# Layer 1's skip product in f32 on four 64x64 quarters of the array, two chunks at a time

## The chip, the cores and the metric

The kernel runs on all 8 cores of one Trainium2 chip. Each core takes one of eight samples and the same weights; the cores exchange nothing. The time is that of the slowest core, in microseconds, measured on the device.

## What is computed

Two layers, each a group norm, a spectral convolution over the lowest 16 x 16 modes, a product over the 64 channels (the skip product), and a residual. The reference, cut to layer 1 and the last lines:

```python
# x: (8, 256, 256, 64) f32
def _L1_conv_ref(x, conv, skip_kernel, skip_bias):
    w = conv[0] + 1j * conv[1]
    x_ft = jnp.fft.rfftn(x, axes=(-3, -2))
    out_trunc = jnp.einsum('bxyi,xyio->bxyo', x_ft[..., :16, :16, :], w)
    out_ft = jnp.zeros(x_ft.shape[:-1] + (64,), dtype=x_ft.dtype)
    out_ft = out_ft.at[..., :16, :16, :].set(out_trunc)
    spectral = jnp.fft.irfftn(out_ft, s=spatial, axes=(-3, -2))
    return spectral + x @ skip_kernel + skip_bias

x = x + _L0_conv_ref(_gn(x), ...)    # silu(spectral + skip) inside
x = x + _L1_conv_ref(_gn(x), ...)
```

## The kernel before

**Stages.** A core runs, each in a block of its own with a barrier between: the first pass (layer 0's statistics and forward transform), layer 0's mixing (products mode by mode), layer 0's pass (which adds layer 0's result to x in SBUF, and takes layer 1's statistics and forward transform), layer 1's mixing, and layer 1's pass. The change is in the last one and at the end of the mixings. The group norm is folded into the weights: the skip weights are scaled by r, and a factor tau scales what is summed in PSUM, which itau takes out again.

**Layer 1's pass** (`layer1_pass`, L1100 to L1272). The sample is 64 chunks of [128, 512], a chunk being 4 blocks of 2 image columns x 64 channels on the partitions by 128 image rows. The engines' lists are written by hand over a common step t from -8 to 67. At step t TensorE

- transposes chunk t with four f32 matmuls into one of BT = 3 banks Tp (L1196);
- for chunk ch = t - 3 sums into one of BR = 3 banks Rp: Whi x Th (L1208), Wlo x Th (L1209), two spectral products of 256 columns with weights S16 [93, 128] (L1212), Whi x Tl (L1216). The weights are 128 x 128 with the 64 x 64 skip matrix twice on the diagonal, as an image column takes 64 partitions. Before it, it waits until the chunk three before has been drained from the bank;
- issues an S product where the table S_AT has one (L558): eight matmuls of 64 columns or four of 128 into one of 2 banks Sp. S_AT puts 8 of the 32 at steps -8 to -1 and the other 24 at steps 4 to 28 without 16. The first 16 are of 64 columns.

ScalarE at step t writes Th, the fp16 high half of q times the transposed chunk (L1233), drains odd chunks t - 4 to SBUF (L1240), and takes the high half Sh of the S product of step t (L566). VectorE at step t splits the S product of step t - 1 (L573: S16 from the bank and Sh), writes Tl, the low half of chunk t (L1263), and drains even chunks t - 4 (L1271). SyncE stores a unit of four chunks, 1 MB, from one of OU = 3 buffers `done` (L1176), the last two units chunk by chunk.

In front of the pass, the end of layer 1's mixing on VectorE: tau and itau (L726 to L728), the skip weights times tau (L729), their fp16 halves (L735, L736), and then the last row copies (L741, L743). `link` makes each wait for the one before it.

Of the kernel before, what the change touches and what calls it, by code (L numbers as in the profile page):

```python
# [130 lines left out]
def program(nc, x, xt, W0, b0, fw, conv, W1, b1, tab_d, tab_f32, tab_g, tab_join0, tab_join1, tab_r, out):  # L131
# [4 lines left out]
    with ctx:  # L136
# [24 lines left out]
        Whi = keep("Whi", [P, P], F16)  # L161
        Wlo = keep("Wlo", [P, P], F16)
# [419 lines left out]
        def mixing(layer, ahead, ahead_in):  # L582
# [4 lines left out]
            with ExitStack() as c:  # L587
# [5 lines left out]
                rq, norm = sb("rq", [P, 1]), sb("norm", [P, 1])  # L593
                wsq, wn = sb("wsq", [P, C]), sb("wn", [P, 1])
# [68 lines left out]
                def _(v):  # L663
# [31 lines left out]
                    v.wait_ge(norm_sems[layer][2], 2)  # L695
                    link(nc.vector.reciprocal(q[:, :], t1[:, :]))
                    link(nc.vector.tensor_scalar(q[:, :], q[:, :], XS, None, ALU.mult))
                    link(nc.vector.reciprocal(rq[:, :], q[:, :]))
                    if layer == 1:

                        link(nc.vector.tensor_tensor(Wt[:, :], ident[:, 0:C], ident[:, C:P], ALU.add))
                        link(nc.vector.tensor_scalar(Wt[:, :], Wt[:, :], rq[:, 0:1], None, ALU.mult))
                        link(nc.vector.tensor_tensor(rq[:, :], rq[:, :], r[:, :], ALU.mult))
                        link(nc.vector.scalar_tensor_tensor(out=Wt[:, :], in0=Wd[:, :], scalar=rq[:, 0:1], in1=Wt[:, :],
                                                            op0=ALU.mult, op1=ALU.add))
                    else:
                        link(nc.vector.tensor_scalar(Wt[:, :], Wd[:, :], r[:, 0:1], None, ALU.mult))
                    link(nc.vector.tensor_tensor(wsq[:, :], Wt[:, :], Wt[:, :], ALU.mult))
                    link(nc.vector.tensor_reduce(wn[:, :], wsq[:, :], AX.X, ALU.add))
                    link(nc.vector.tensor_tensor(bsq[:, :], beta[:, :], beta[:, :], ALU.mult))  # L710
                    link(nc.vector.tensor_reduce(bsum[:, :], bsq[:, :], AX.X, ALU.add))
                    link(nc.vector.tensor_tensor(wn[0:1, :], wn[0:1, :], bsum[:, :], ALU.add))
                    for weights in (Wskip,) if layer == 0 else (Whi, Wlo):
                        last = nc.vector.memset(weights[:, :], 0.0)
                    link(last)
# [6 lines left out]
                    link(nc.vector.tensor_tensor(norm[:, :], norm[:, :], wn[:, :], ALU.add), "norms")  # L722
# [399 lines left out]
        def layer1_pass():  # L1122
            KR = 31
            K3 = 3 * KR
            with ExitStack() as c:
# [14 lines left out]
                Th, Tl = sb("Th", [P, NT, CH], F16), sb("Tl", [P, NT, CH], F16)  # L1140
                done = [place.rearrange("p (k n) -> p k n", n=CH)
# [6 lines left out]
                tr_ready, th_ready, tl_ready = sem("turned_ready"), sem("high_ready"), sem("low_ready")  # L1148
                z_ready, out_act, out_dve = sem("sum_ready"), sem("out_by_act"), sem("out_by_dve")
# [3 lines left out]
                def by_act(ch):  # L1153
                    return ch % 2 == 1

                def wait_out(eng, end):
                    eng.wait_ge(out_act, end // 2)
                    eng.wait_ge(out_dve, end - end // 2)
# [3 lines left out]
                def _(sp):  # L1162
# [7 lines left out]
                    def store(u):  # L1170
                        to = out[UNITS // MSTEPS * COLUMNS1[u * UC // SCH] + u % HB].rearrange("p (k n) -> p k n", n=CH)

                        cuts = UC if u >= UNITS - 2 else 1
                        for k in range(0, UC, UC // cuts):
                            wait_out(sp, UC * u + k + UC // cuts)
                            sp.dma_start(to[:, k:k + UC // cuts], done[u % OU][:, k:k + UC // cuts]).then_inc(stored[u % OU], 16)  # L1176
# [4 lines left out]
                    for s in range(OU):  # L1181
                        last = sum(UC - 1 for u in (UNITS - 2, UNITS - 1) if u % OU == s)
                        sp.wait_ge(stored[s], 16 * (len(range(s, UNITS, OU)) + last))

                @block.tensor
                def _(pe):
                    for t in STEPS:
                        if 0 <= t < NCH:
                            st, k = t // SCH, t % SCH
                            if k == 0 and st >= SLOTS:  # L1190
# [9 lines left out]
                        if 0 <= ch < NCH:  # L1200
                            z, old = Rp[ch % BR], ch - BR
                            if old >= 0:

                                pe.wait_ge(*((out_act, old // 2 + 1) if by_act(old) else (out_dve, old // 2 + 1)))
                            if ch in S_NEEDED:
                                pe.wait_ge(s_done, S_NEEDED[ch])
                            pe.wait_ge(th_ready, ch + 1)
                            nc.tensor.matmul(z[:, :], Whi[:, :], Th[:, ch % NT, :], start=True, stop=False)  # L1208
                            nc.tensor.matmul(z[:, :], Wlo[:, :], Th[:, ch % NT, :], start=False, stop=False)  # L1209
                            for i in range(2):  # L1210
                                w0 = (MW * COLUMNS1[ch // SCH] + 4 * (ch % SCH) + 2 * i) % (W // 2)
                                nc.tensor.matmul(z[:, H * i:H * i + H],  # L1212
                                                 S16[0:K3, ch // HC, w0:w0 + 2, :].rearrange("p w c -> p (w c)"),
                                                 G16[0:K3, :], start=False, stop=False)
                            pe.wait_ge(tl_ready, ch + 1)
                            nc.tensor.matmul(z[:, :], Whi[:, :], Tl[:, ch % NT, :], start=False, stop=True).then_inc(z_ready, 1)  # L1216
# [9 lines left out]
                def _(act):  # L1226
                    rows_by_act(Qf, Q16, high, third)
                    for t in STEPS:
                        if 0 <= t < NCH:
                            act.wait_ge(tr_ready, t + 1)  # L1230

                            wait_past(act, z_ready, t - NT + 1)
                            nc.scalar.activation(Th[:, t % NT, :], Tp[t % BT][:, :], ACT.Copy, scale=q[:, 0:1]).then_inc(th_ready, 1)  # L1233
                        ch = t - LAG - 1
                        if 0 <= ch < NCH and by_act(ch):
                            u = ch // UC
                            act.wait_ge(z_ready, ch + 1)

                            wait_past(act, stored[u % OU], 16 * (u // OU))
                            nc.scalar.activation(done[u % OU][:, ch % UC, :], Rp[ch % BR][:, :], ACT.Copy, scale=itau[:, 0:1])\  # L1240
                                .then_inc(out_act, 1)
# [12 lines left out]
                def _(v):  # L1254
                    for t in range(-S_EARLY, NCH + LAG + 2):
# [5 lines left out]
                        if 0 <= t < NCH:  # L1261
# [81 lines left out]
```

## Time and profile before

| | |
|---|---|
| Time, median of 2 runs | 410.89 us (410.11 to 411.66) |
| The profiled execution | 409.05 us, of which the slowest core's span is 407.2 us |
| Spans of the eight cores | 396.0 to 407.2 us |
| TensorE busy (share of the span) | 318.7 us (78%) |
| VectorE | 256.9 us (63%) |
| ScalarE | 216.3 us (53%) |
| GpSimd | 88.8 us (22%) |
| DMA, mean over the span | 216 GB/s |

The profile is of one execution on its slowest core. An instruction group is named by its line (L1196), the tile that it writes and those it reads. A stretch's granted clock is 1.00 at 2.4 GHz and 0.50 at 1.2 GHz. PE is TensorE's matmuls and PEld its weight loads, DVE VectorE, ACT ScalarE, SP SyncE. A share of busy time is a mean over stages with different limits; layer 1's pass lies at about 300 to 407 us. A row's duration holds the way out of the pipeline, so that the next row begins before it ends; "x8" rows merge neighbours.

### The profile page before, as it was taken

The page shows a single profiled execution, that of the slowest core. Times are in us where ns is not written, and L with a number is a line of the kernel's source. Part 1 is how long each engine was busy: PE and PEld are TensorE (multiplying, and loading weights), DVE is VectorE, ACT ScalarE, POOL GpSimd, SP SyncE. Part 2 cuts the span into 40 slices and gives each one's busy share as a digit, 9 for nine tenths or more (in the row PEclk, how much of TensorE's full clock was granted, in tenths as well). Part 3 has the DMA queues.
Part 4 walks back from the last instruction along what each step waited for, and adds up shares of the span by engine and source line. Part 5 has one row for each costly group of instructions (what it writes and reads, how often), then busy time and mean ns, then how long its engine had stood idle before and what let it go on. Part 6 is the DMA issues. An engine that isn't in the chain of part 4 may idle for free. (4 is left out here: it accounts for less than half of the span.)

```text
span 407.2 us, 9165 instructions; the slowest of 8 cores (396.0 to 407.2 us)
## 1 busy us (share of the span) xinstructions
PE 318.7 (78%) x3636; PEld 231.8 (57%) x3636; DVE 256.9 (63%) x821; ACT 216.3 (53%) x362; POOL 88.8 (22%) x82
## 2 busy tenths in 40 slices
PE   0567688653672788999999999564839999999996
PEld 0114223443661486988778676254528777777773
DVE  0098399470000382358895998963179899987775
ACT  1124323531221563777866555634466899977774
POOL 0000000020000023778787799300020000000000
PEclk9999878958578655999999999878775999999999
DMA  7997999999849411577958653806000384444447
GB/s 201 313 342 240 317 328 351 341 334 314 324 153 319 179 53 52 165 269 241 361 193 271 262 176 137 314 11 219 3 2 0 106 307 208 193 171 193 196 196 295
DMA packets 15103, 88.06 MB, mean 216 GB/s; under 512 B 1780, under 2 KB 2388, under 8 KB 7892
## 3 DMA queue, kind: packets, MB, share of 16 engines
q1 hardware_dynamic: 15060, 87.47, 61.4%
q8 instruction: 29, 0.48, 0.5%
q14 instruction: 14, 0.11, 0.1%
HBM read 68.59 MB, written 18.87 MB: 215 GB/s over the span
## 5 line engine op out<-in xcount | busy, mean ns | idle before, releaser
L1093 POOL TENSOR_TENSOR tiles<-tiles,act_out 128x512 f32<-128x512 f32 x64 | 80.5, 1273 | 30.0 <-ACT act_out L1059 29.5
L986 PE MATMUL Rp<-Wskip,xts 128*128 128x128 f32 x512 | 74.1, 291 | 2.1 <-PEq L587 1.8
L986 PEld LDWEIGHTS Rp<-Wskip,xts 128*128 128x128 f32 x512 | 70.7, 204 | 8.2 <-ACT act_out L1059 2.9
L220 DVE BATCH_NORM_STATS2 bst<-tiles 128x6 f32<-128x64 f32 (+1 forms) x352 | 57.3, 241 | 7.6 <-POOL tiles L1093 7.6
L220 DVE BATCH_NORM_STATS2 rows<-tiles 128x6 f32<-128x256 f32 x128 | 42.3, 410 | 27.1 <-DMA tiles<-in_x 27.0
L1059 ACT ACTIVATE act_out<-Rp,itau 128x512 f32<-128x512 f32 x64 | 43.5, 683 | 21.8 <-PE Rp L998 20.7
L173 PE MATMUL Yp<-tiles,tab 128*64 128x512 f32 x128 | 35.7, 712 | 24.6 <-DMA Rt<-in_tab_r 13.3
L1263 DVE SCALAR_TENSOR_TENSOR Tl<-Tp,q,Th 128x512 f16<-128x512 f32 x64 | 47.4, 744 | 9.9 <-ACT Th L1233 9.8
L573 DVE TENSOR_TENSOR S<-Sp,Sh 99x512 f16<-99x512 f32 (+1 forms) x56 | 38.2, 683 | 22.2 <-ACT Sh L566 21.8
L1233 ACT ACTIVATE Th<-Tp,q 128x512 f16<-128x512 f32 x64 | 43.7, 684 | 13.3 <-PE Tp L1196 12.7
L566 ACT ACTIVATE Sh<-Sp,tab 99x512 f16<-99x512 f32 (+1 forms) x56 | 38.1, 685 | 9.3 <-PE Sp L558 7.3
L633 DVE COPY Ob_m<-Op_m 128x512 f32<-128x512 f32 x8 | 5.5, 691 | 55.2 <-PE Op_m L828 55.2
L1196 PE MATMUL Tp<-tab,tiles 128*128 128x128 f32 x256 | 40.2, 283 | 0.1
L173 PEld LDWEIGHTS Yp<-tiles,tab 128*64 128x64 f32 x128 | 10.1, 161 | 48.6 <-issue 18.9
L460 ACT ACTIVATE xts<-Yp 128x512 f32<-128x512 f32 x16 | 9.6, 597 | 49.2 <-PE Yp L173 49.2
L1196 PEld LDWEIGHTS Tp<-tab,tiles 128*128 128x128 f32 x256 | 31.4, 147 | 3.7 <-DVE Tl L1263 0.5
L558 PE MATMUL Sp<-D,rows 96*99 96x64 f16 (+3 forms) x320 | 26.8, 225 | 6.5 <-DVE rows L539 6.5
L558 PEld LDWEIGHTS Sp<-D,rows 96*99 96x99 f16 (+1 forms) x320 | 25.4, 140 | 9.9 <-DVE rows L539 7.3
L530 POOL COPY rows<-rows 32x528 f16<-32x528 f16 (+1 forms) x6 | 5.3, 904 | 100.0 <-ACT rows L521 100.0
L998 PE MATMUL Rp<-S,G 99*128 99x512 f16 x64 | 25.1, 398 | 1.5 <-DVE S L573 1.5
L1208 PE MATMUL Rp<-Th,Whi 128*128 128x512 f16 x64 | 24.5, 383 | 0.1
L1212 PE MATMUL Rp<-G,S 93*128 93x256 f16 x128 | 24.5, 272 | 0.0
(179 smaller groups left out, 434.6 us busy)
## 6 DMA issues: line engine op xcount, KB each, us to landing
tiles<-in_x SPq DMA_DIRECT2D x11, 2048.0 KB, 17.8
xts<-in_xt SPq DMA_DIRECT2D x32, 512.0 KB, 4.9
out<-xts SPq DMA_DIRECT2D x10, 1024.0 KB, 4.4
tiles<-in_fw SPq DMA_DIRECT2D x4, 2048.0 KB, 16.9
more_weights_ahead<-in_fw SPq DMA_DIRECT2D x3, 2048.0 KB, 33.1
S<-in_conv SPq DMA_DIRECT2D x6, 1024.0 KB, 7.1
out<-rows SPq DMA_DIRECT2D x4, 1024.0 KB, 3.9
xts<-in_fw SPq DMA_DIRECT2D x1, 2048.0 KB, 13.3
```

The source lines that it names most:

```text
L173: last = nc.tensor.matmul(bank[rows * t:rows * t + rows, :], Fh[:, hb, 0:rows], tile[:, hb].rearrange("p (w c) -> p w c", c=C)[:, wide * j ...
L220: return nc.vector.bn_stats(bst[:, st, g, :], tiles.rearrange("p t b (w c) -> p (t b w) c", c=C)[:, :, 2 * g:2 * g + 2])
L558: last = nc.tensor.matmul(bank[0:K3, width * u:width * u + width], Q16[:, o0 + u].rearrange("p a k -> p (a k)"), D16[:, P * half + w0:P * ...
L566: return nc.scalar.activation(Sh[0:K3, n % 2, :].rearrange("p (w o) -> p w o", o=o), bank[0:K3, :].rearrange("p (o w) -> p w o", o=o), ACT ...
L573: return nc.vector.tensor_tensor(S16[0:K3, half, w0:w0 + width, o0:o0 + o], bank[0:K3, :].rearrange("p (o w) -> p w o", o=o), Sh[0:K3, n % ...
L986: last = nc.tensor.matmul(Rp[ch % BR][:, P * i:P * i + P], xts[:, u % XT, P * wp:P * wp + P], Wskip[:, :], start=i == 0, stop=False)
L998: nc.tensor.matmul(Rp[t % BR][:, :], G16[0:K3, P * hb:P * hb + P], S16[0:K3, t // HC, w0:w0 + 8, :].rearrange("p w c -> p (w c)"), start=F ...
L1059: nc.scalar.activation(act_out[:, ch % AO, :], Rp[ch % BR][:, :], ACT.Silu, scale=itau[:, 0:1])\
L1093: nc.gpsimd.tensor_tensor(chunk(ch), chunk(ch), act_out[:, ch % AO, :], ALU.add).then_inc(x1_ready, 1)
L1196: last = nc.tensor.transpose(Tp[t % BT][:, P * i:P * i + P], tiles[:, SLOT1[st], hb, P * wp:P * wp + P], ident)
L1233: nc.scalar.activation(Th[:, t % NT, :], Tp[t % BT][:, :], ACT.Copy, scale=q[:, 0:1]).then_inc(th_ready, 1)
L1263: nc.vector.scalar_tensor_tensor(out=Tl[:, t % NT, :], in0=Tp[t % BT][:, :], scalar=q[:, 0:1], in1=Th[:, t % NT, :], op0=ALU.mult, op1=ALU ...
```

## The change

The transposed chunk is kept in f32 (T), copied from PSUM by VectorE for even chunks and by ScalarE for odd ones; Th, Tl, Whi and Wlo are gone. Chunks are summed two at a time, into two banks: one for the odd image columns, one for the even ones, each with chunk ch on partitions 0 to 63 and chunk ch + 1 on 64 to 127. The weights are the 64 x 64 matrix, once on partitions 0 to 63 and once on 64 to 127. At odd steps t TensorE issues for the pair ch = t - 3 eight spectral matmuls of 64 weight columns and then four f32 skip matmuls of [64, 64] by [64, 512], one on each quarter of the array. VectorE drains the even half of a pair and ScalarE the odd half. BT, BR, NT, OU, LAG stay 3, 3, 5, 3, 3. A unit is stored by two DMAs of 64 partitions each. `place(t)` orders the chunks of a unit 0, 2, 1, 3. In the mixings the factor q, the norm of the weights and the fp16 split are left out. The core of the diff:

```diff
@@ mixing, VectorE
-                    link(nc.vector.reciprocal(q[:, :], t1[:, :]))
-                    link(nc.vector.tensor_scalar(q[:, :], q[:, :], XS, None, ALU.mult))
-                    link(nc.vector.reciprocal(rq[:, :], q[:, :]))
...
-                    link(nc.vector.tensor_scalar(Wt[:, :], Wt[:, :], tau[:, 0:1], None, ALU.mult))
-
-                    halves = [slice(0, C), slice(C, P)]
                     if layer == 0:
-                        link([nc.vector.tensor_copy(Wskip[h, h], Wt[h]) for h in halves][-1])
+                        link([nc.vector.tensor_scalar(Wskip[h, h], Wt[h], tau[h, 0:1], None, ALU.mult)
+                              for h in (slice(0, C), slice(C, P))][-1])
                     else:
-                        link([nc.vector.tensor_copy(Whi[h, h], Wt[h]) for h in halves][-1])
-                        link([nc.vector.tensor_tensor(Wlo[h, h], Wt[h], Whi[h, h], ALU.subtract) for h in halves][-1])
+                        link(nc.vector.tensor_scalar(Wskip[:, 0:C], Wt[:, :], tau[:, 0:1], None, ALU.mult))
@@ layer1_pass
+                def put_out(odd, pair):
+
+                    u = pair // 2
+                    to, bank = done[u % OU][:, odd, pair % 2], Rp[(2 * pair + odd) % BR][:, :]
+                    if odd:
+                        return nc.scalar.activation(to, bank, ACT.Copy, scale=itau[:, 0:1])
+                    return nc.vector.tensor_scalar(to, bank, itau[:, 0:1], None, ALU.mult)
@@ SyncE
-                            wait_out(sp, UC * u + k + UC // cuts)
-                            sp.dma_start(to[:, k:k + UC // cuts], done[u % OU][:, k:k + UC // cuts]).then_inc(stored[u % OU], 16)
+                            sp.wait_ge(out_dve, 2 * u + ks.stop)
+                            sp.wait_ge(out_act, 2 * u + ks.stop)
+                            for s in range(2):
+                                sp.dma_start(to[s][:, :, ks], done[u % OU][C * s:C * s + C, :, ks]).then_inc(stored[u % OU], 16)
@@ TensorE
-                            wait_past(pe, tl_ready, t - BT + 1)
+                            if t >= BT:
+
+                                pe.wait_ge(turned_by(t - BT), (t - BT) // 2 + 1)
...
+                        if 0 <= ch < NCH and ch % 2 == 0:
+                            sums = [Rp[(ch + odd) % BR] for odd in range(2)]
+
+                            if ch + 1 >= BR:
+                                pe.wait_ge(out_act, (ch - 2) // 2)
+                                pe.wait_ge(out_dve, ch // 2)
                             if ch in S_NEEDED:
                                 pe.wait_ge(s_done, S_NEEDED[ch])
...
+                            for odd in range(2):
+                                for i in range(2):
+                                    for s in range(2):
+                                        w = (MW * COLUMNS1[ch // SCH] + 4 * (place(ch + s) % SCH) + 2 * i + odd) % (W // 2)
+                                        nc.tensor.matmul(sums[odd][C * s:C * s + C, H * i:H * i + H],
+                                                         S16[0:K3, ch // HC, w, :], G16[0:K3, :], start=i == 0, stop=False)
+                            pe.wait_ge(t_dve, ch // 2 + 1)
+                            pe.wait_ge(t_act, ch // 2 + 1)
+                            for s in range(2):
+                                for odd in range(2):
+                                    last = nc.tensor.matmul(sums[odd][C * s:C * s + C, :], Wskip[C * odd:C * odd + C, 0:C],
+                                                            T[C * odd:C * odd + C, (ch + s) % NT, :], start=False, stop=True)
+                                    if s == 1:
+                                        last.then_inc(z_ready, 1)
@@ VectorE
                             s_split(s_bank(Sp, Rp[1:], n), K3, Sh, S16, n).then_inc(s_done, 1)
...
+                        if 0 <= ch < NCH and ch % 2 == 0:
                             u = ch // UC
                             v.wait_ge(z_ready, ch + 1)
...
+                            wait_past(v, stored[u % OU], 32 * (u // OU))
+                            put_out(0, ch // 2).then_inc(out_dve, 1)
+                        if 0 <= t < NCH and t % 2 == 0:
+                            v.wait_ge(tr_ready, t + 1)
+
+                            wait_past(v, z_ready, (t - NT) // 2 * 2 + 2)
+                            nc.vector.tensor_copy(T[:, t % NT, :], Tp[t % BT][:, :]).then_inc(t_dve, 1)
```

## Rows read from the trace of the kernel before

**Rows 1.** Windows over layer 1's pass: stretch, its us, busy us of each engine, clock, DMA.
```profile
310.00:314.50 4.50, 4.37 (x22) 3.64 (x21) 4.04 (x6) 3.56 (x7) 0.00 (x0) 0.50 0.00 0
314.50:317.19 2.69, 2.69 (x26) 2.09 (x25) 1.51 (x3) 1.32 (x3) 0.00 (x0) 1.00 0.00 0
317.19:328.97 11.78, 11.78 (x121) 9.19 (x119) 11.29 (x18) 10.64 (x19) 0.00 (x0) 1.00 0.51 184
328.97:354.90 25.93, 25.93 (x220) 19.68 (x217) 25.82 (x41) 24.57 (x42) 0.00 (x0) 1.00 0.53 213
354.90:399.58 44.68, 44.59 (x308) 32.46 (x306) 36.13 (x54) 33.44 (x52) 0.00 (x0) 1.00 0.50 209
```

**Rows 2.** Chain of waits in layer 1's pass: start us, us, what.
```profile
316.55 0.34 PE Sp L558 x8
...
346.89 0.60 DVE S L573
...
349.40 0.66 DVE rows L1271
...
357.06 0.22 PE Rp L1212 x2
357.50 0.44 PE Tp L1196 x4
```

**Rows 3.** Timeline of TensorE, tiles of the array: start us, us, instructions [idle before].
```profile
20.04 3.65 PE L173 MATMUL Yp<-tiles,tab 128*64 128x512 f32 x16 [1.01 <-DMA tiles<-in_x]
...
174.40 0.52 PE L558 MATMUL Sp<-D,rows 96*99 96x64 f16 x8
174.85 1.07 PE L173 MATMUL Fp<-tiles,tab 128*32 128x512 f32 x8
175.85 0.39 PE L998 MATMUL Rp<-S,G 99*128 99x512 f16 x1
...
269.18 1.53 PE L212 MATMUL Fp<-Rt,Xall 128*64 128x128 f32 x16
```

**Rows 4.** Timeline around S products and the head of the pass.
```profile
310.91 0.68 ACT L566 ACTIVATE Sh<-Rp,tab 93x512 f16<-93x512 f32 x1 [0.22 <-DVE S L573]
...
311.62 0.69 DVE L573 TENSOR_TENSOR S<-Rp,Sh 93x512 f16<-93x512 f32 x1 [0.21 <-ACT Sh L566]
...
313.02 0.72 PEld L1196 LDWEIGHTS Tp<-tab,tiles 128*128 128x128 f32 x4 [0.53 <-DVE Tl L1263]
...
316.38 0.50 PE L558 MATMUL Sp<-D,rows 96*93 96x64 f16 x8
...
316.93 0.68 ACT L566 ACTIVATE Sh<-Sp,tab 93x512 f16<-93x512 f32 x1 [0.53 <-PE Sp L558]
...
354.23 0.39 PE L558 MATMUL Sp<-D,rows 96*93 96x128 f16 x4
```

**Rows 5.** Timeline of the last us.
```profile
395.85 0.33 SPq L1176 DMA_DIRECT2D out<-xts  x1
...
399.87 0.74 DVE L1271 TENSOR_SCALAR rows<-Rp,itau 128x512 f32<-128x512 f32 x1
...
400.66 0.10 PEld L1208 LDWEIGHTS Rp<-Th,Whi 128*128 128x128 f16 x1 [0.44 <-DVE rows L1271]
...
403.49 0.69 ACT L1240 ACTIVATE xts<-Rp,itau 128x512 f32<-128x512 f32 x1 [1.05 <-PE Rp L1216]
```

**Rows 6.** L633, VectorE copying 512 f32 columns from PSUM: ns min/median/max.
```profile
L633 DVE COPY Ob_m<-Op_m x8: 691/691/692, 95.7 to 293.3; 128x512 f32<-128x512 f32 x8
```

**Rows 7.** Timeline of the end of layer 1's mixing.
```profile
297.06 0.25 DVE L729 TENSOR_SCALAR Wt_m<-Wt_m,tau 128x64 f32<-128x64 f32 x1
...
298.26 0.86 DVE L741 COPY rows<-Jp_m 32x256 f32<-32x256 f32 x2
```

**Rows 8.** DMA issues at 357 to 399 us: count, KB each, median us to landing.
```profile
out<-xts SPq DMA_DIRECT2D x6, 1024.0 KB, 4.3
```

**Rows 9.** A window of the first pass, columns as in rows 1.
```profile
23.70:29.60 5.90, 3.65 (x16) 1.06 (x16) 5.90 (x20) 1.20 (x2) 0.00 (x0) 1.00 1.00 333
```

More of the change, by code:

```diff
@@ L692, in _ @@
                             link(last, f"modes{a}")
-                    v.wait_ge(norm_sems[layer][2], 2)
-                    link(nc.vector.reciprocal(q[:, :], t1[:, :]))
-                    link(nc.vector.tensor_scalar(q[:, :], q[:, :], XS, None, ALU.mult))
-                    link(nc.vector.reciprocal(rq[:, :], q[:, :]))
                     if layer == 1:
                         link(nc.vector.tensor_tensor(Wt[:, :], ident[:, 0:C], ident[:, C:P], ALU.add))
-                        link(nc.vector.tensor_scalar(Wt[:, :], Wt[:, :], rq[:, 0:1], None, ALU.mult))
-                        link(nc.vector.tensor_tensor(rq[:, :], rq[:, :], r[:, :], ALU.mult))
-                        link(nc.vector.scalar_tensor_tensor(out=Wt[:, :], in0=Wd[:, :], scalar=rq[:, 0:1], in1=Wt[:, :],
+                        link(nc.vector.scalar_tensor_tensor(out=Wt[:, :], in0=Wd[:, :], scalar=r[:, 0:1], in1=Wt[:, :],
                                                             op0=ALU.mult, op1=ALU.add))
@@ L707, in _ @@
                         link(nc.vector.tensor_scalar(Wt[:, :], Wd[:, :], r[:, 0:1], None, ALU.mult))
-                    link(nc.vector.tensor_tensor(wsq[:, :], Wt[:, :], Wt[:, :], ALU.mult))
-                    link(nc.vector.tensor_reduce(wn[:, :], wsq[:, :], AX.X, ALU.add))
                     link(nc.vector.tensor_tensor(bsq[:, :], beta[:, :], beta[:, :], ALU.mult))
                     link(nc.vector.tensor_reduce(bsum[:, :], bsq[:, :], AX.X, ALU.add))
[L712 to L715, printed above, removed]
+                    if layer == 0:
+                        link(nc.vector.memset(Wskip[:, :], 0.0))
                     for _ in bring_out(v, nc.vector.tensor_copy, 1, out_v):
@@ L721, in _ @@
                     link(nc.vector.tensor_reduce(norm[:, :], squares[:, :], AX.X, ALU.add))
-                    link(nc.vector.tensor_tensor(norm[:, :], norm[:, :], wn[:, :], ALU.add), "norms")
+                    link(nc.vector.tensor_tensor(norm[0:1, :], norm[0:1, :], bsum[:, :], ALU.add), "norms")
                     v.wait_ge(pe_s, 1)
@@ L1170, in store @@
                     def store(u):
-                        to = out[UNITS // MSTEPS * COLUMNS1[u * UC // SCH] + u % HB].rearrange("p (k n) -> p k n", n=CH)
-                        cuts = UC if u >= UNITS - 2 else 1
-                        for k in range(0, UC, UC // cuts):
-                            wait_out(sp, UC * u + k + UC // cuts)
-                            sp.dma_start(to[:, k:k + UC // cuts], done[u % OU][:, k:k + UC // cuts]).then_inc(stored[u % OU], 16)
+                        to = out[UNITS // MSTEPS * COLUMNS1[u * UC // SCH] + u % HB]\
+                            .rearrange("(odd c) (s k n) -> s c odd k n", odd=2, s=2, k=2)
+                        for ks in (slice(0, 1), slice(1, 2)) if u >= UNITS - 2 else (slice(0, 2),):
+                            sp.wait_ge(out_dve, 2 * u + ks.stop)
+                            sp.wait_ge(out_act, 2 * u + ks.stop)
+                            for s in range(2):
+                                sp.dma_start(to[s][:, :, ks], done[u % OU][C * s:C * s + C, :, ks]).then_inc(stored[u % OU], 16)
                     todo = [(SCH * (SLOT1.index(SLOT1[st]) + 1), load, st) for st in range(SLOTS, MSTEPS)]
@@ L1181, in _ @@
                     for s in range(OU):
-                        last = sum(UC - 1 for u in (UNITS - 2, UNITS - 1) if u % OU == s)
-                        sp.wait_ge(stored[s], 16 * (len(range(s, UNITS, OU)) + last))
+                        last = sum(2 for u in (UNITS - 2, UNITS - 1) if u % OU == s)
+                        sp.wait_ge(stored[s], 16 * (2 * len(range(s, UNITS, OU)) + last))
                 @block.tensor
@@ L1205, in _ @@
                             if ch in S_NEEDED:
                                 pe.wait_ge(s_done, S_NEEDED[ch])
[L1207 to L1214, printed above, removed]
```

56 lines of the change are left out of this document (18 added, 38 removed).

## The prediction

> **What bounds the kernel now.** I read the windows over layer 1's pass first [rows 1]. The windows at 317.19, 328.97, 354.90 and 399.58 us are cut where chunks 2, 9, 26 and 60 begin their skip product, so 7, 17 and 34 chunks lie between them: 1.68, 1.53 and 1.31 us a chunk. TensorE is busy the whole of each; VectorE is busy 25.82 of 25.93 us in the second and far less in the third. The chain of waits says the same in pieces [rows 2]. In the first stretch it runs over TensorE alone: four transposes 0.44 us, each fp16 product of 512 columns 0.22, the two spectral products together 0.22, and 0.34 for an S product of eight matmuls. After the S products end it is TensorE again: 0.44 + 4 x 0.22 = 1.31. In between it runs over VectorE (S split 0.60, drain 0.66), but TensorE's own sum there, 1.31 + 0.22 for an S product of four wide matmuls, is 1.53 as well: both are full. So a pair of chunks costs 3.36, 3.07 and 2.61 us, and three fp16 products, 1.31 us a pair, are what the change replaces.
>
> **What the new skip product costs.** In f32 every matmul is two records (the transform at L173 has 128 records in the first pass, for 64 calls). The nearest rows are L173's [rows 3]: 16 records of 512 columns on two column halves took 3.65 us, eight groups of two at 0.43; and 8 records on four column strips took 1.07 us to their end, and 1.00 until the next kind of matmul began, where one after the other they would be 3.4. So column tiles run side by side. The change needs four quarters, two of which lie above each other (rows 0-63 and 64-127 of the same columns, into two banks), and no row of this trace shows two row halves at once. The bounds are 1.00 us a pair (all four at once) and 1.86 (the row halves one after the other: two more groups of 0.43). I take 1.00, the row with four tiles.
>
> The spectral products become eight matmuls of 64 columns, in twos on the column halves. Sixteen records of that shape at L212 took 1.53 us [rows 3], part of it at the lower clock: at most 0.19 for two, of 128 columns in f32, and every one has weights of its own. Eight in twos of 256 fp16 columns stream the 0.44 us a pair that they take now; the upper bound is one after the other, 0.87.
>
> Leaving the full array for tiles has a price. L173's four tiles started 0.45 us after the first of eight S matmuls [rows 3] where 0.34 is usual [rows 2]: 0.10. And 1.00 us for two groups of 0.43 leaves 0.14, of which about 0.10 is the way back. A pair now switches three times: full to column halves, to quarters, and back. The last is in the 1.00. The first and second add 0.10 each. The Trainium skill (TensorEngine Tiling (Array Packing), Key Properties) speaks against this change in so many words: changing the tiling mode drains TensorE. The trace agrees, with the 0.10 above. Without that rule and those gaps the sum below would be some 8.4 us lower (three times 0.10 in 20 cycles, twice in 12), which is +0.7 us.
>
> So a steady pair on TensorE is 1.00 + 0.87 (eight transposes) + 0.10 + 0.44 + 0.10 = 2.50 us, where it was 2.61: 0.11 us gained, not the half microsecond that 1.31 against 0.85 promises.
>
> **What the new waits cost.** There are still three Rp banks, but a pair needs two at once. Pair p's odd bank is pair p-1's even bank, so its first spectral matmul now waits until VectorE has drained the even half of the pair just before it; behind this wait stand the spectral and skip products, the next S product and the next transposes, and ScalarE and VectorE wait for those. Before, a chunk waited for the drain three chunks back.
>
> Without S products this is hidden: from the skip's first record, sum ready at 1.07, +0.04, drain 0.74, +0.06 = 1.91, while TensorE is busy with the eight transposes until 1.00 + 0.87 + 0.10 = 1.97. The cover is 0.06 us.
>
> With S products it is not. In VectorE's list, step t first splits the S product of step t-1 and then drains pair t-4; and TensorE issues the S product of step t-1 right after pair t-4. So the chain of a cycle, from the skip's first record, is: S product starts 1.00; its eight matmuls 0.50 [rows 4]; to ScalarE 0.04; ScalarE's Sh to VectorE's start 0.71 [rows 4]; the split 0.60 to the next operation [rows 2]; the drain 0.74, to TensorE 0.06 [rows 5]; eight spectral matmuls 0.44; switch 0.10. Sum 4.19 us. With the wide S products (0.39 for 0.50 [rows 4]) it is 4.08. TensorE's own work in such a cycle is 3.18 and 2.93 (1.00 + two S products of 0.34 or 0.22 + 0.87 + 0.20 + 0.44, less rounding). S products are issued at steps 4 to 28 without 16; the odd steps 5 to 27 are the ones that follow a pair, 12 cycles, 4 of them narrow: 4 x 4.19 + 8 x 4.08 = 49.4 us. Now the same steps are the stretch from 317.19 to 354.90, 37.7 us. That is the loss, 11.7 us.
>
> Taken off: the low-half operation and one fp16 high half become plain f32 copies, 0.69 on VectorE [rows 6] and about the same on ScalarE, one of either a pair. VectorE and ScalarE then have under 3 us a pair; they cost nothing here.
>
> **The ends.** At the end of layer 1's mixing VectorE ran L729 0.25, two casts and two subtractions, then the last row copies, 297.06 to 298.26 [rows 7]. One tensor_scalar of L729's shape remains, 0.25 + 0.04, and ScalarE's pass begins 0.9 us earlier. The links removed at the mixings' start (L696 to L712, about 2 us) gain nothing: VectorE's next operations wait for mode products that wait for weights. In layer 0 the saved link lies before a wait for the joined rows.
>
> The head: the transposes of step 3 start at 313.02 [rows 4] as now, since the same split and VectorE's first copy precede them; at the lower clock 0.85, half the spectral work at 0.43, the clock rises near 314.5 [rows 1], the rest 0.22 and switches: first skip record at 314.8. One cycle with the S product of step 4, 1.00 + 0.44 + 0.34 + 0.44 + 0.10 + 0.44 + 0.10 = 2.86: 317.7. Then 49.4: 367.1. Then 18 cycles, 17 of 2.50 and one without transposes bound by its bank (1.91 + 0.44 + 0.10): 412.0. Sum ready 413.1, drained 413.8. The last store's end came 3.0 us after ScalarE's last drain ended at 404.18 [rows 5]; now two stores of half the partitions are issued one behind the other, 0.33 for an issue [rows 5] and about 0.4 until the second is out: 417.2. Less 0.9: 416.3, against 407.2. That is +9.1 us. Stores in between are two instead of one a unit, in 4 KB pieces; SP is idle then, 1 MB lands in 4.3 us [rows 8], and a buffer is wanted again 7 us or more after its store; uncovered they would add to each unit what they are longer.
>
> Against the profiled execution, 409.05 us, the sum is 418.2. The runs' median, 410.89, is 1.8 above that execution, so the measured time should be near **420.0 us**.
>
> **Rivals.**
> *The bank chain doesn't decide (0.14), the other side.* Place: the wait ahead of the spectral matmuls at steps 7 to 29. TensorE is ready for them 2.66 us after the skip's first record (2.41 with a wide S product); my chain frees the bank at 3.65 and 3.54. If the drain came by 2.66 and 2.41, the 12 cycles take 4 x 3.18 + 8 x 2.93 = 36.2, 13.2 less: 406.8 us. It is no change from the point where the drain comes 0.76 us sooner than I sum. For it: VectorE and ScalarE lose work, and each row I add is short. Against it: the order in both lists is fixed.
> *Row halves one after the other (0.10).* 0.86 us more in each of 32 pairs, 27.4: 447 us. For it: no row shows row halves together. The Trainium skill (TensorEngine Tiling (Array Packing), Restrictions and Gotchas) lets row tiles run together if they write different banks, and sees a conflict where they share one. These write different banks; no row here shows either case.
> *The clock falls where TensorE waits (0.06).* Each of the 12 cycles leaves it idle for about 1.1 us. At the lower level the chain's TensorE parts double, about 1.85 a cycle, 22 us: 442. Against it: in the first pass TensorE worked 3.65 of 5.90 us, with gaps of 2.2, and was granted 1.00 [rows 9].
> *Something else (0.06)*, spread over the three verdicts.
>
> **How the numbers follow.** The forecast (0.64) has a range of its own of 416 to 424: 0.05 us on a cycle step is 1.6 us over 32 pairs. About 2% is what a measurement can tell from no change, and 2% is 8.2 us, so of the 0.64 I give 0.39 to slower and 0.25 to within. Slower: 0.39 + 0.10 + 0.06 + 0.02 = 0.57. Within 2%: 0.25 + 0.12 (most of the first rival) + 0.02 = 0.39. Faster: 0.04. The range 405 to 424 takes in the forecast and the first rival and leaves out the two dear ones and some of the rest, about 0.2.
>
> **What would show it.** In the profile after: skip groups of four records 7 ns apart and two groups 0.45 us apart (right), or two and two (row halves serial); pairs 4.1 to 4.2 us apart while S products run and 2.50 after; the wait of the spectral matmuls for VectorE's drain about 12 times, near 1.1 us each, where no such wait is long now; granted clock 1.00 from 315 us on. Pairs under 3.3 us in the S stretch would make the prediction wrong.

## The result, and the profile after

The changed kernel takes 424.22 us (median of 11 runs, lowest 421.87) beside 409.86 for the kernel before (median of 10): ratio 1.0329 [1.0288, 1.037], some 14 us slower. Some executions of these kernels run with a lower granted clock on one die or on both (one of the 11 took 453.2 us, at a mean clock of 0.76 to 0.78 on every core), and the ratios leave them out. The profiled execution took 423.04 us with a span of 421.2 us on core 2, so its span grew by 14.0 us, where the prediction had 9.1.

The windows over layer 1's pass in the changed kernel are cut at skip groups (L1214 now), so that the first holds the 12 cycles with S products, and the second 18 pairs. The columns are those of [rows 1].

```profile
316.67:368.04 51.37, 38.13 (x410) 23.50 (x408) 29.86 (x48) 27.46 (x48) 0.00 (x0) 1.00 0.60 161
368.04:414.84 46.80, 45.85 (x426) 24.78 (x425) 24.15 (x36) 22.60 (x35) 0.00 (x0) 1.00 0.81 200
```

The first stretch was 37.7 us long before, with TensorE busy throughout [rows 1]. Now it takes 51.37 us, and TensorE is busy for 38.13 of them: 13.2 us stand open, and VectorE and ScalarE are far from full (29.86 and 27.46). No engine is the bound; a chain of waits is. The second stretch costs 2.60 us a pair, which is 2.63 in the last window of [rows 1] (44.68 over 17). The granted clock is 1.00 in both.

One cycle of the first stretch, in the timeline of the changed kernel (L1214 skip, L556 S product, L1192 transposes, L564 Sh on ScalarE, L571 split and L1150 drain on VectorE, L1208 spectral):

```profile
325.39 1.09 PE L1214 MATMUL Rp<-T,Wskip 64*64 64x512 f32 x8
...
326.41 0.54 PE L556 MATMUL Sp<-D,rows 96*93 96x64 f16 x8
...
326.99 0.68 ACT L564 ACTIVATE Sh<-Sp,tab 93x512 f16<-93x512 f32 x1 [2.05 <-PE Sp L556]
...
327.71 0.69 DVE L571 TENSOR_TENSOR S<-Sp,Sh 93x512 f16<-93x512 f32 x1 [1.82 <-ACT Sh L564]
...
328.32 0.74 DVE L1150 TENSOR_SCALAR xts<-Rp,itau 128x512 f32<-128x512 f32 x1
...
329.20 0.63 PE L1208 MATMUL Rp<-G,S 93*64 93x256 f16 x8 [0.97 <-DVE xts L1150]
...
329.76 0.21 PEld L1214 LDWEIGHTS Rp<-T,Wskip 64*64 64x64 f32 x8 [0.20 <-DVE T L1271]
```

The sums of the pair at 325.39 lie in their banks soon after 326.4, yet VectorE drains the even half at 328.32 only: in its list the split at 327.71 stands ahead, and that one waits for ScalarE's Sh, which waits for the S product at 326.41. TensorE's next spectral matmuls stand until the drain has ended. The cycle is 4.37 us. The waits from 313.5 to 416 us (engine and line, what it waited for: us in total, times, longest) count it:

```profile
ACT Sh L564 <- PE Sp L556: 23.7, 13, 2.5
DVE S L571 <- ACT Sh L564: 21.8, 13, 2.3
...
PE Rp L1208 <- DVE xts L1150: 8.6, 8, 1.4
...
PE Rp L1208 <- DVE rows L1150: 4.5, 4, 1.1
...
PE Rp L1208 <- ACT xts L1149: 1.1, 1, 1.1
```

The last three are TensorE's waits for the bank: 13 of them, 14.2 us together. One, 0.95 us before the last pair at 414.28, lies behind the S products. The other 12, one a cycle, are the 13.2 us that stand open in the first stretch. The profile puts one of them, at 346.25 us, down to ScalarE's drain, but that had ended by 345.35; VectorE's ended at 346.16.

A steady pair in the same timeline:

```profile
388.85 1.09 PE L1214 MATMUL Rp<-T,Wskip 64*64 64x512 f32 x8
...
389.87 1.09 PE L1192 MATMUL Tp<-tab,tiles 128*128 128x128 f32 x8
389.99 0.75 DVE L1150 TENSOR_SCALAR xts<-Rp,itau 128x512 f32<-128x512 f32 x1 [1.25 <-PE Rp L1214]
...
390.89 0.63 PE L1208 MATMUL Rp<-G,S 93*64 93x256 f16 x8
```

Eight f32 records of 512 columns are done in 1.02 us. The records of the first group start at 388.845, 388.852, 388.858 and 388.865, those of the second 0.48 us later: four records, one on each quarter, begin within 0.02 us. In the other pairs the steps between them are 6 to 8 ns too.

At the end of the mixing the chain is shorter, as the timeline from L708 (L721 before the change) to the pass's first operation on ScalarE shows:

```profile
294.67 0.16 DVE L708 TENSOR_REDUCE norm_m<-squares_m 128x1 f32<-128x8 f32 x1 [0.79 <-ACT rows L742]
...
296.91 0.25 DVE L720 TENSOR_SCALAR Wskip<-Wt_m,tau 128x64 f32<-128x64 f32 x1
...
298.73 3.43 ACT L519 ACTIVATE rows<-rows,tau 32x496 f16<-32x496 f32 x5 [0.95 <-PEq L585]
```

That is 4.06 us, against 5.09 before (294.82 to 299.91 there). The end of the kernel is longer. The timeline's last rows:

```profile
414.84 1.09 PE L1214 MATMUL Rp<-T,Wskip 64*64 64x512 f32 x8
415.98 0.75 DVE L1150 TENSOR_SCALAR xts<-Rp,itau 128x512 f32<-128x512 f32 x1 [1.84 <-PE Rp L1214]
416.02 0.69 ACT L1149 ACTIVATE xts<-Rp,itau 128x512 f32<-128x512 f32 x1 [1.91 <-PE Rp L1214]
416.78 1.25 SPq L1170 DMA_DIRECT2D out<-xts  x2
```

From the last drain's end, 416.73, to the end of the span it is 4.5 us. Before it was 3.0 [rows 5].

### The profile page after: what moved, and what is told of

It is laid out like the page before. It is cut to its first block and busy times, and to the rows that moved or that the text cites. A ratio compares the mean times of both kernels' runs of the same rounds, so it can differ in the third digit from the quotient of the medians.

```text
span 421.2 us, 9473 instructions; the slowest of 8 cores (412.7 to 421.2 us)
## 1 busy us (share of the span) xinstructions
PE 318.6 (76%) x3828; PEld 217.4 (52%) x3828; DVE 230.7 (55%) x768; ACT 195.4 (46%) x330; POOL 88.7 (21%) x82
## 5 line engine op out<-in xcount | busy, mean ns | idle before, releaser
L571 DVE TENSOR_TENSOR S<-Sp,Sh 99x512 f16<-99x512 f32 (+1 forms) x56 | 38.3, 683 | 42.8 <-ACT Sh L564 42.7
L171 PE MATMUL Yp<-tiles,tab 128*64 128x512 f32 x128 | 34.2, 683 | 23.8 <-DMA Rt<-in_tab_r 13.2
L564 ACT ACTIVATE Sh<-Sp,tab 99x512 f16<-99x512 f32 (+1 forms) x56 | 38.1, 684 | 30.2 <-PE Sp L556 28.8
L1192 PE MATMUL Tp<-tab,tiles 128*128 128x128 f32 x256 | 38.4, 288 | 0.1
L1192 PEld LDWEIGHTS Tp<-tab,tiles 128*128 128x128 f32 x256 | 28.8, 146 | 15.1 <-ACT T L1234 12.2
L1214 PE MATMUL Rp<-T,Wskip 64*64 64x512 f32 x256 | 34.9, 615 | 0.0
L556 PEld LDWEIGHTS Sp<-D,rows 96*99 96x99 f16 (+1 forms) x320 | 24.3, 141 | 15.6 <-DVE S L571 8.9
L1208 PE MATMUL Rp<-G,S 93*64 93x256 f16 x256 | 20.4, 280 | 14.2 <-DVE xts L1150 8.6
L556 PE MATMUL Sp<-D,rows 96*99 96x64 f16 (+3 forms) x320 | 27.3, 227 | 5.0 <-DVE rows L537 5.0
L1150 DVE TENSOR_SCALAR xts<-Rp,itau 128x512 f32<-128x512 f32 x22 | 16.4, 746 | 18.7 <-PE Rp L1214 18.7
L742 ACT ACTIVATE rows<-Ob_m 128x512 bf16<-128x512 f32 x16 | 10.1, 630 | 27.6 <-DVE Ob_m L630 27.4
```

Of the source, the lines that this page charges most:

```text
L171: last = nc.tensor.matmul(bank[rows * t:rows * t + rows, :], Fh[:, hb, 0:rows], tile[:, hb].rearrange("p (w c) -> p w c", c=C)[:, wide * j ...
L556: last = nc.tensor.matmul(bank[0:K3, width * u:width * u + width], Q16[:, o0 + u].rearrange("p a k -> p (a k)"), D16[:, P * half + w0:P * ...
L564: return nc.scalar.activation(Sh[0:K3, n % 2, :].rearrange("p (w o) -> p w o", o=o), bank[0:K3, :].rearrange("p (o w) -> p w o", o=o), ACT ...
L571: return nc.vector.tensor_tensor(S16[0:K3, half, w0:w0 + width, o0:o0 + o], bank[0:K3, :].rearrange("p (o w) -> p w o", o=o), Sh[0:K3, n % ...
L1150: return nc.vector.tensor_scalar(to, bank, itau[:, 0:1], None, ALU.mult)
L1192: last = nc.tensor.transpose(Tp[t % BT][:, P * i:P * i + P], tiles[:, SLOT1[st], hb, P * wp:P * wp + P], ident)
```

## Experiments

Stretches below are read as above: the 12 cycles with S products, from the second skip group on, and the pairs behind them. An interval in brackets is the 95% one.

| Kernel | 12 cycles, us | steady pair, us | median, us | ratio to before |
|---|---|---|---|---|
| before | 37.7 | 2.63 | 409.86 | 1 |
| changed | 51.37 | 2.60 | 424.22 | 1.0329 [1.0288, 1.037] |
| drain ahead of the split | 37.30 | 2.60 | 411.44 | 1.0037 [0.9993, 1.0081] |
| four Rp banks | 37.6 | 2.60 | 413.38 | 1.0061 [1.0037, 1.0086] |
| S product ahead of the pair | 37.0 | 2.60 | 413.44 (one run) | |
| whole-array spectral | 51.02 | 2.56 | 423.42 | 1.032 [1.0283, 1.0356] |
| one store | 51.4 | 2.60 | 423.71 | 1.0339 [1.0307, 1.0372] |
| drain first, spectral, one store | 35.86 | 2.565 | 407.29 | 0.993 [0.9904, 0.9956] |
| four banks, spectral | 36.66 | 2.48 | 410.71 | 1.0011 [0.9982, 1.0041] |
| all four edits | 35.86 | 2.48 | 406.89 | 0.9915 [0.9886, 0.9945] |

Ratios are against the kernel before on the same chip. Medians of different rows come from different chips and are compared through their ratios.

### VectorE drains before it splits

The order of two blocks in VectorE's list, and nothing else:

```diff
-                        if t - 1 in S_AT:
-                            ...
-                            s_split(s_bank(Sp, Rp[1:], n), K3, Sh, S16, n).then_inc(s_done, 1)
                         ch = t - LAG - 1
                         if 0 <= ch < NCH and ch % 2 == 0:
                             ...
                             put_out(0, ch // 2).then_inc(out_dve, 1)
+                        if t - 1 in S_AT:
+                            ...
+                            s_split(s_bank(Sp, Rp[1:], n), K3, Sh, S16, n).then_inc(s_done, 1)
```

> The changed kernel with one swap in VectorE's list: in a step it drains the even half of the pair before it splits the S product. Theory (bank chain through the split): the 12 pair cycles with S products fall from 4.36 and 4.25 us to TensorE's own work, 2.60 + two S products of 0.34 or 0.22, so 3.29 and 3.04; 4 x 1.07 + 8 x 1.20 = 13.9 us less, and the kernel stands within 1% of the one before the change; pairs after the S products stay at 2.60. Rival (the f32 quarters or VectorE and ScalarE themselves are the bound there): the order alone moves the cycles by under 0.3 us each, under 4 us in all. Rival (clock): no change of the order matters, as the clock is the same.

Windows of this kernel, and a cycle in its timeline:

```profile
322.36:359.66 37.30, 37.30 (x411) 23.17 (x410) 30.40 (x47) 26.64 (x47) 0.00 (x0) 1.00 0.75 210
359.66:406.45 46.79, 45.84 (x426) 24.78 (x424) 24.68 (x37) 23.32 (x37) 0.00 (x0) 1.00 0.86 210
```

```profile
336.56 0.42 PE L556 MATMUL Sp<-D,rows 96*93 96x128 f16 x4
336.68 0.75 DVE L1150 TENSOR_SCALAR rows<-Rp,itau 128x512 f32<-128x512 f32 x1
...
337.74 0.69 DVE L571 TENSOR_TENSOR S<-Sp,Sh 93x512 f16<-93x512 f32 x1 [0.30 <-ACT Sh L564]
338.03 0.63 PE L1208 MATMUL Rp<-G,S 93*64 93x256 f16 x8
```

The drain starts at 336.68, 0.12 us after the S product, and the spectral matmuls follow at 338.03, where the second half of the transposes leaves the array to them. TensorE is busy for all of the 37.30 us; before this edit the same work took 51.37. The 14.1 us are the whole of the change's loss, and one ordering takes them away.

### Four banks for the sums

```diff
-                BT, BR, NT, OU, LAG = 3, 3, 5, 3, 3
+                BT, BR, NT, OU, LAG = 2, 4, 5, 3, 3
-                            if ch + 1 >= BR:
+                            if ch >= BR:
                                 pe.wait_ge(out_act, (ch - 2) // 2)
-                                pe.wait_ge(out_dve, ch // 2)
+                                pe.wait_ge(out_dve, (ch - 2) // 2)
```

> The changed kernel with four banks for the sums and two for the transposes (three and three), so that a pair waits for the drain of the pair before the last. Theory (bank chain): the S cycles fall to about 3.29 and 3.04 us as with the swapped order, 13.9 us less; steady pairs stay at 2.60, as only 0.06 to 0.1 us of drain stood near the path there. Rival (two transpose banks are too few): T waits for the copy of the chunk two before, and steady pairs grow past 2.60, by up to 0.6 us for a copy not hidden, which gives back 18 x 0.6 = 11 us. Rival (VectorE's order itself, not the bank): no gain.

The bank comes from the transposes, which have two now. The 12 cycles take 37.6 us with VectorE's list untouched: the wait needs both the late drain and the shared bank. A steady pair still takes 2.60 us, though the drain of the pair before no longer stands in front of its spectral matmuls. TensorE in the steady stretch:

```profile
386.76 1.09 PE L1192 MATMUL Tp<-tab,tiles 128*128 128x128 f32 x8
386.88 0.75 DVE L1150 TENSOR_SCALAR xts<-Rp,itau 128x512 f32<-128x512 f32 x1 [1.25 <-PE Rp L1214]
...
387.78 0.63 PE L1208 MATMUL Rp<-G,S 93*64 93x256 f16 x8
```

So the 1.02 us from the transposes to the spectral matmuls is TensorE's own.

The two transpose banks do cost something at the head of the pass. The third chunk's transposes wait there for VectorE to empty a bank. TensorE in the changed kernel, where the four chunks' transposes follow each other, and then in this one:

```profile
308.91 3.98 PE L1192 MATMUL Tp<-tab,tiles 128*128 128x128 f32 x16
```

```profile
311.97 1.97 PE L1192 MATMUL Tp<-tab,tiles 128*128 128x128 f32 x8 [0.92 <-DVE T L1271]
...
314.86 1.99 PE L1214 MATMUL Rp<-T,Wskip 64*64 64x512 f32 x8
```

From ScalarE's first operation of the pass (298.73 and 298.91) it is 15.0 us to the first skip group in the changed kernel and 15.9 here. The granted clock is 0.50 until 313.5 us there and until 318.3 here, so that the skip group at 314.86 takes 1.92 us instead of 1.02, and the second group begins at 316.67 there and at 319.40 here: 17.9 and 20.5 us from ScalarE's first operation. All eight cores of this kernel have the wait and 19.6 to 20.5 us; the changed kernel has 17.2 to 17.9 on seven cores and 19.9 on one. So some 2 us are lost at the head: 0.9 of them are the wait, and the rest is the later rise of the clock. That the wait delays the rise isn't shown, since three cores of the kernel with the drain ahead of the split have 19.8 to 19.9 us with three transpose banks.

### The S product ahead of the pair

```diff
+                        if t in S_AT:
+                            ...
+                            s_product(s_bank(Sp, Rp[1:], n), Q16, n, S_OPS[n][0]).then_inc(s_ready, 1)
                         ch = t - LAG
                         if 0 <= ch < NCH and ch % 2 == 0:
                             ...
-                        if t in S_AT:
-                            ...
```

> The changed kernel with TensorE issuing the S product of a step before that step's pair instead of behind it. Theory (bank chain through the split): the S product, Sh and the split now run beside the pair's own 1.6 us, the drain follows the sum at once, and the S cycles fall to near 3.3 and 3.05 us, 13 to 14 us less. Rival (ScalarE and VectorE too loaded with S products for a 3.3 us cycle): cycles stay above 3.8 us, under 6 us less.

The cycles are 3.32 us with narrow S products and 3.06 with wide ones. It is the third way to break the chain, this time at its start, and in the one execution it takes away the same 14 us (51.37 to 37.0).

### Half of the quarters

This kernel leaves out the skip product of the odd image columns, which are rows 64 to 127 of the array.

```diff
...
-                                for odd in range(2):
+                                for odd in range(1):
                                     last = nc.tensor.matmul(sums[odd][C * s:C * s + C, :], ...)
...
-                                        last.then_inc(z_ready, 1)
+                                        last.then_inc(z_ready, 2)
```

> The changed kernel without the skip matmuls of the odd image columns (rows 64 to 127 of the array), so that half of the skip product is left out. If the four quarters run side by side, the time stays within 1 us and the pairs at 2.60 and 4.25 to 4.36 us. If the row halves take turns, each pair is 0.86 us shorter, 27 us in all.

On a core at full clock the time of the skip product stays what it was, with four records in place of eight:

```profile
388.41 1.07 PE L1214 MATMUL Rp<-T,Wskip 64*64 64x512 f32 x4
389.42 1.09 PE L1192 MATMUL Tp<-tab,tiles 128*128 128x128 f32 x8
```

The cycles are 4.35 and 4.23 us and the pairs 2.59: the rows 64 to 127 cost no time, and the row halves do not take turns. Not expected was the total, 461.89 us in the one execution. The windows of core 0 and core 2 over the same 20 us:

```profile
380.00:400.00 20.00, 20.00 (x156) 10.66 (x155) 10.09 (x16) 9.71 (x16) 0.00 (x0) 1.00 0.84 204
...
380.00:400.00 20.00, 20.00 (x86) 10.09 (x86) 6.41 (x9) 5.16 (x9) 0.00 (x0) 0.50 0.43 105
```

On core 2 the granted clock is 0.50 from 370.4 us to the end, though TensorE is busy through these 20 us on both cores, and a pair takes 4.79 us there. In the profiled execution of the changed kernel it is 1.00 on every core all through these stretches. That the idle quarters brought it down isn't shown: this is one execution, and in one of the changed kernel's, the 453.2 us above, the clock was low as well, with all four quarters in use.

### Spectral products on the whole array

With the table's columns in another order the weights of a pair's two chunks lie side by side, and four matmuls of 128 weight columns replace eight of 64. Layer 0's pass reads the same table with a stride for it; the stretches compared here lie behind that pass.

```diff
-                                    for s in range(2):
-                                        w = (... + 4 * (place(ch + s) % SCH) + 2 * i + odd) % (W // 2)
-                                        nc.tensor.matmul(sums[odd][C * s:C * s + C, H * i:H * i + H],
-                                                         S16[0:K3, ch // HC, w, :], G16[0:K3, :], ...)
+                                    w = (... + 4 * (place(ch) % SCH) + 2 * i + odd) % (W // 2)
+                                    w = w // 16 * 16 + w % 8 * 2
+                                    nc.tensor.matmul(sums[odd][:, H * i:H * i + H],
+                                                     S16[0:K3, ch // HC, w:w + 2, :].rearrange("p w c -> p (w c)"),
+                                                     G16[0:K3, :], start=i == 0, stop=False)
```

> The changed kernel with the spectral products of a pair as four matmuls of 128 weight columns on the whole array, in place of eight on its column halves. The table of the inverse transform has its image columns in another order, so that columns w and w + 8 stand side by side in S16; all sums are the same. Theory (a switch of tiling costs TensorE about 0.09 us and the first weight load behind it): the switch between transposes and spectral products goes, 0.20 us from the last transpose to the first spectral matmul becomes 0.11, and the group itself 0.53 for 0.56, so steady pairs fall from 2.60 to 2.47 or 2.50 and S cycles from 4.36 and 4.25 by 0.03 (there the switch is hidden by the wait): 2 to 3 us less in all. Rival (the slots are paced by the weight loads and not by the tiling): no change, under 0.5 us.

A miss: 2.56 us a pair, where 2.47 to 2.50 was expected.

```profile
389.73 1.09 PE L1217 MATMUL Rp<-T,Wskip 64*64 64x512 f32 x8
390.75 1.09 PE L1194 MATMUL Tp<-tab,tiles 128*128 128x128 f32 x8
390.87 0.75 DVE L1152 TENSOR_SCALAR xts<-Rp,itau 128x512 f32<-128x512 f32 x1 [1.22 <-PE Rp L1217]
...
391.77 0.49 PE L1210 MATMUL Rp<-G,S 93*128 93x256 f16 x3
```

The drain ends at 391.62 and the spectral matmuls start 0.15 us later, at 391.77, 2.04 us after the skip product, as in the changed kernel. Two things end at that point, TensorE's own work and the bank. This edit takes one of them away and the four banks took the other; neither alone shows a gain there. The 0.04 us come from the way into the skip product, which is shorter now.

### Both of them

> The changed kernel with four banks for the sums and the spectral products on the whole array. With three banks the whole-array products left 0.20 us between the last transpose and the first spectral matmul, and steady pairs at 2.56. Theory (there the switch is gone and the bank takes its place: the drain's end plus 0.15 us is just when they start): with four banks the gap is 0.11 and steady pairs are 2.47 to 2.49; S cycles about 2.95 to 3.2. Rival (the 0.20 is no switch of tiling but the way from 128 rows to 93, or from f32 to fp16): the gap stays 0.20 and steady pairs stay at 2.56.

TensorE in the steady stretch:

```profile
380.01 0.60 PE L1210 MATMUL Rp<-G,S 93*128 93x256 f16 x4
380.54 1.09 PE L1217 MATMUL Rp<-T,Wskip 64*64 64x512 f32 x8
381.56 1.09 PE L1194 MATMUL Tp<-tab,tiles 128*128 128x128 f32 x8
382.49 0.60 PE L1210 MATMUL Rp<-G,S 93*128 93x256 f16 x4
```

2.48 us a pair. From transposes to spectral matmuls it is 0.93 us instead of 1.02, and from these to the skip product 0.53 instead of 0.56: 0.12 us a pair. The edit takes away one change of the array's tiling and halves the number of spectral matmuls; the 0.09 us in front of the first of them are argued to be the change's, and the two weren't taken apart. The Trainium skill (TensorEngine Tiling (Array Packing), Key Properties) says that such a change drains TensorE; the trace agrees, as the way to the spectral matmuls is 0.09 us shorter without it.

### One store of 128 partitions

```diff
-                            for s in range(2):
-                                sp.dma_start(to[s][:, :, ks], done[u % OU][C * s:C * s + C, :, ks]).then_inc(stored[u % OU], 16)
+                            sp.dma_start(to[:, :, ks], done[u % OU][:, :, ks]).then_inc(stored[u % OU], 16)
```

> The changed kernel with a unit of the output stored by one DMA of 128 partitions and 8 KB in a piece (the output's layout in memory is another, and the host's unpacking of it), in place of two DMAs of 64 partitions and 4 KB pieces. Theory (the two stores cost only at the end): pairs stay at 2.60, 4.36 and 4.25; the last drain's end to the end of the span falls from 4.5 us to about 3.3; 1 to 1.5 us less in all. Rival (stores hold back the drains of the steady stretch through their buffers): steady pairs fall as well, more than 3 us in all.

Issues at 365 to 405 us, the changed kernel first (what, count, KB each, median us to landing), and then this one:

```profile
out<-xts SPq DMA_DIRECT2D x10, 512.0 KB, 5.4
out<-rows SPq DMA_DIRECT2D x4, 512.0 KB, 5.4
```

```profile
out<-xts SPq DMA_DIRECT2D x5, 1024.0 KB, 3.9
out<-rows SPq DMA_DIRECT2D x2, 1024.0 KB, 4.8
```

A unit lands sooner, the cycles and pairs stay the same, and from the last drain's end to the end it is 3.65 us where it was 4.5. The 0.8 us, less than the 1 to 1.5 expected, are seen in the trace and not in the medians, whose intervals are wider. The stores between cost nothing in either form.

### The edits together

> The changed kernel with three edits together: VectorE drains before it splits, the spectral products on the whole array, and one store a unit. If the causes add up: 13 to 14 us, 3 us and 1.2 us less than the changed kernel, about 406 to 408 us, 0.5 to 1% under the kernel before the change. If TensorE's steady pair doesn't go below 2.60, the same as the kernel before.

> The changed kernel with four edits: four banks for the sums, spectral products on the whole array, VectorE drains before it splits, one store a unit. Theory (causes add up): steady pairs 2.48 and S cycles 3.2 and 2.9; 1.5 to 2 us less than with three banks, about 405 to 406 us, about 1% under the kernel before the change. Rival (gap of 0.20 intrinsic): the same as with three banks, 407.

The windows of the last one:

```profile
321.81:357.67 35.86, 35.86 (x361) 23.14 (x360) 30.36 (x47) 26.69 (x47) 0.00 (x0) 1.00 0.61 233
357.67:401.40 43.73, 43.73 (x354) 24.64 (x353) 24.49 (x37) 23.17 (x37) 0.00 (x0) 1.00 0.52 215
```

With the drain ahead of the split, four banks, spectral products on the whole array and one store, the f32 skip product takes 406.89 us, 0.9915 [0.9886, 0.9945] of the kernel before, the lowest ratio here: under 1, and by less than 2%. Against 37.7 and 18 x 2.63 the two stretches gain 1.8 and 3.6 us, of which about 1 is the last interval, 1.56 us, as the last pair waits for no drain.

The two combinations differ by the four banks, and their intervals overlap. The trace says why: with the four banks the steady stretch is 2.4 us shorter (43.73 for 46.15), and from ScalarE's first operation of the pass to the second skip group it is 20.2 us for 18.0. All eight cores wait 0.92 us for VectorE's copy at the head and have 19.3 to 20.3 us there; with three banks they have 16.9 to 18.0. The head gives back what the steady pairs gain.

## Why the prediction came out as it did

The mechanism was right and the sum was short. The forecast for the profiled execution, 418.2 us, stands against 423.04, and 420.0 against a median of 424.22; that is just above the range, which ended at 424. By steps:

**Row and quarter tiles.** Right: 1.02 us for a pair's skip product (forecast 1.00). The second rival, row halves in turn, is out by the records 7 ns apart and by the kernel with half the quarters. The trace agrees with the rule of the Trainium skill (TensorEngine Tiling (Array Packing), Restrictions and Gotchas) that row tiles write different banks: the two halves, on banks of their own, run together in these 1.02 us. Two that share a bank no run shows.

**The bank chain.** Right in its place and all its members: twelve waits of 1.10 us on average (forecast "about 12 times, near 1.1 us each"), and three edits that each break one link bring the cycles back to TensorE's own 3.3 and 3.0. The first rival, that this chain would not decide, falls. What failed is the size of the step, 4.19 and 4.08 us, where 4.36 and 4.25 were measured; over 12 cycles +2.0 us. The largest piece is "to TensorE 0.06". From the drain's end at 329.06 to the spectral matmuls at 329.20 it is 0.14. [rows 5] had shown the weight load of another product 0.05 us after a drain. Why it is longer here is open; the switch of tiling is not the reason, as the whole-array product waits 0.15 too. The rest is 0.02 or 0.04 in the skip and S products, 0.01 in ScalarE's pass and the split, and 0.02 into the skip.

**The steady pair.** The step "1.00 + 0.87 + 0.10 + 0.44 + 0.10 = 2.50" was mis-sized: 1.02 + 1.02 + 0.56 = 2.60, over 18 pairs +1.8 us with the last interval (2.59 for 2.46). Half of it lies in the transposes and the switch behind them, 1.02 for 0.97; with whole-array products behind them they take 0.93 rather than 0.87. The cover of 0.06 us between bank and TensorE was in truth none: both end 2.04 us after the skip product starts, so that either edit alone was of no use there. That the expected half microsecond a pair would come to almost nothing was right (2.63 to 2.60).

**The ends.** The mixing gained 1.03 us (forecast 0.9), and the first skip product began at 313.69 (forecast 314.8 less 0.9); the cycle behind it took 2.98 for 2.86. The end was the third step of the wrong size: 5.2 us from the last skip product, measured 6.36. "0.33 for an issue" came from a store of 128 partitions; one of 64 takes about 0.6, and there are two; then the last bytes land later too, as the kernel with one store, at 3.65 us from drain to end, shows for 0.8 of the 1.5 us that the end is longer than before.

**The clock.** It stayed at 1.00 on all eight cores of the profiled execution, with TensorE idle for 13.2 of 51.37 us on core 2; as a cost of these waits that rival falls.

Together: +2.0 cycles, +1.8 steady, +1.2 the end, +0.1 head, -0.2 start of the pass = +4.9 us of span, which is 421.2 less 416.3. Each of the three had been taken as the nearest row without its small gaps, and the errors all had one sign.

## What to carry to other kernels

When a product is summed for two chunks at once, count the banks again: with three banks and two taken at a time, the next pair waits for the drain just before it, and any wait placed ahead of that drain in an engine's list becomes TensorE's. Put the drain ahead of work that waits on something newer, or give the pair a bank more, before judging the new product by its own cost; and look at the head of the stage too, where the bank taken from the transposes cost 2 us here. In a sum of a cycle of eight links, measure each link from the start of one operation to the start of the next, since gaps of 0.02 to 0.08 us repeated 30 times are 4 us.

## What the runs showed of the hardware

- Four f32 products of 64x64 weights by 512 columns, on the four quarters and into two banks, take 1.02 us together, and two of them 1.01.
- Spectral products on the whole array, with one change of the array's tiling fewer and four matmuls for eight, save 0.12 us a pair once no bank is waited for: 2.60 against 2.48.
- In the one execution with half of the quarters idle the granted clock was 0.50 on core 2 from 370.4 us on, and on core 5 from 376 to 417 us, while TensorE counted as busy for all of 376 to 417 us on both. With all four quarters in use it was 1.00 there on all cores of the profiled execution, with TensorE idle a quarter of the first stretch. Whether the idle quarters were the reason is open.
- Two stores of 64 partitions and 4 KB pieces occupy the queues longer than one of 128 partitions and 8 KB pieces with the same bytes. At 365 to 405 us, DMA of the changed kernel and then of the one with a single store (queue, packets, MB, share of 16 engines):

```profile
q1 hardware_dynamic: 2110, 7.73, 80.1%
```

```profile
q1 hardware_dynamic: 1107, 8.15, 48.8%
```

Of 16 x 40 us that is 0.24 us a packet with 4 KB pieces and 0.28 with 8 KB, the few small packets counted in: the same bytes cost 1.7 times as much. It cost no time here: a steady pair takes 2.60 us with either.
